# Spreading the routing steps of a tiled attention loop, and transposing expert blocks two ahead

## What was changed

The slot table `PLANS` has new numbers. For batches 0 to 3 the transposes move from slot 9 to 13, the gate matmuls from 10 to 17, the ranks from 18 to 25 (batch 3: 23), the sends from 22 to 29 (batch 3: 25). The later batches have tables of their own. `LATE` is one batch lower, so batch 5 has its plain halves and low halves on VectorE and its transposes in the XSWAP bank. The ranks of batches 0 to 2 are written into the XT bank, beside the gate words, instead of into `attb`, and those of batch 3 into the X16 bank; `window_read` holds the next uses of the XT bank until ScalarE has read it. The special early places of `gate_out` and `ranks_out` at `u == 1` and of `ranks` ahead of the convolution go. VectorE takes the routing steps batch by batch. In the expert stage the block rows are transposed two blocks ahead, into three buffers instead of two; ScalarE copies them after the second of a block's four GELUs instead of ahead of the first, and TensorE transposes behind the first layer's matmuls.

```diff
@@ -96,7 +96,8 @@
 
 BATCH = [(2 * b, 2) for b in range(NG // 2 - 1)] + [(NG - 2, 1), (NG - 1, 1)]
 NB = len(BATCH)
-LATE = NG // 2 - 2
+LATE = NG // 2 - 3
+WINDOWS = 3
 
 
 def stats_slot(b):
@@ -105,28 +106,33 @@
 
 
 
-STEADY = dict(norm=(1, 2, 3), halves=(4, 5, 6, 7), low=(6, 8), turned=9, xs=10, gate=10, gate_out=11, logits=11, top=(13, 13),
-              index=(13, 14), classes=(15, 16), tanh=17, weights=18, ranks=18, ranks_out=19, place=21, send=(22, 23, 24, 25, 26, 27, 28, 29))
-PLANS = {b: STEADY for b in range(4)}
-PLANS[4] = dict(norm=(1, 2, 3), halves=(4, 5, 6, 7), low=(6, 8), turned=9, xs=10, gate=10, gate_out=11, logits=11, top=(12, 12),
-                index=(13, 13), classes=(14, 14), tanh=15, weights=15, ranks=15, ranks_out=15, place=16, send=(17, 17, 18, 18, 19, 19, 20, 20))
-PLANS[5] = dict(norm=(1, 1, 1), halves=(2, 2, 3, 3), low=(3, 4), turned=5, xs=6, gate=6, gate_out=6, logits=7, top=(7, 8),
-                index=(8, 9), classes=(9, 9), tanh=10, weights=10, ranks=10, ranks_out=11, place=11, send=(13, 13, 14, 14, 15, 15, 16, 16))
-PLANS[6] = dict(norm=(1, 1, 1), halves=(2, 2, 3, 3), low=(3, 4), turned=4, xs=5, gate=5, gate_out=5, logits=5, top=(6, 6),
-                index=(6, 6), classes=(7, 7), tanh=7, weights=7, ranks=8, ranks_out=8, place=9, send=(9, 9, 10, 10, 11, 11, 12, 12))
-PLANS[7] = dict(norm=(1, 1, 1), halves=(2, 2), low=(3,), turned=3, xs=4, gate=4, gate_out=4, logits=4, top=(5,),
-                index=(5,), classes=(5, 5), tanh=5, weights=5, ranks=6, ranks_out=6, place=7, send=(9, 9, 9, 9))
-PLANS[8] = dict(norm=(1, 1, 1), halves=(2, 2), low=(2,), turned=2, xs=3, gate=3, gate_out=3, logits=3, top=(4,),
+STEADY = dict(norm=(1, 2, 3), halves=(5, 6, 7, 8), low=(6, 8), turned=13, xs=14, gate=17, gate_out=18, logits=20, top=(21, 21),
+              index=(21, 22), classes=(22, 23), tanh=24, weights=25, ranks=25, ranks_out=26, place=29,
+              send=(29, 30, 31, 32, 33, 34, 35, 36))
+PLANS = {b: STEADY for b in range(2)}
+PLANS[2] = dict(STEADY, send=(29, 30, 30, 31, 31, 32, 32, 33))
+PLANS[3] = dict(STEADY, classes=(22, 22), tanh=23, weights=24, ranks=23, ranks_out=23, place=24, send=(25, 25, 26, 26, 27, 27, 28, 28))
+PLANS[4] = dict(norm=(1, 2, 3), halves=(5, 6, 7, 8), low=(6, 8), turned=13, xs=14, gate=15, gate_out=15, logits=16, top=(16, 16),
+                index=(17, 17), classes=(18, 18), tanh=19, weights=19, ranks=19, ranks_out=19, place=20, send=(20, 20, 21, 21, 22, 22, 23, 23))
+PLANS[5] = dict(norm=(1, 1, 1), halves=(2, 3, 4, 5), low=(4, 6), turned=8, xs=8, gate=9, gate_out=9, logits=10, top=(10, 11),
+                index=(11, 11), classes=(12, 12), tanh=13, weights=13, ranks=13, ranks_out=14, place=14, send=(15, 15, 15, 16, 16, 16, 17, 17))
+PLANS[6] = dict(norm=(1, 1, 1), halves=(2, 2, 3, 3), low=(3, 4), turned=5, xs=5, gate=6, gate_out=6, logits=6, top=(6, 6),
+                index=(7, 7), classes=(7, 7), tanh=8, weights=8, ranks=8, ranks_out=9, place=9, send=(10, 10, 11, 11, 12, 12, 13, 13))
+PLANS[7] = dict(norm=(1, 1, 1), halves=(2, 2), low=(3,), turned=4, xs=4, gate=5, gate_out=5, logits=5, top=(5,),
+                index=(5,), classes=(6, 6), tanh=6, weights=6, ranks=7, ranks_out=7, place=7, send=(9, 9, 9, 9))
+PLANS[8] = dict(norm=(1, 1, 1), halves=(2, 2), low=(2,), turned=3, xs=3, gate=3, gate_out=3, logits=3, top=(4,),
                 index=(4,), classes=(4, 4), tanh=4, weights=4, ranks=5, ranks_out=5, place=5, send=(6, 6, 6, 6))
 
 
+def parts(b, step, g, u):
+
+    slots = PLANS[b][step]
+    return [k for k, slot in enumerate(slots if isinstance(slots, tuple) else (slots,)) if stats_slot(b) + slot == 4 * g + u]
+
+
 def due(step, g, u):
 
-    for b in range(NB):
-        slots = PLANS[b][step]
-        for k, slot in enumerate(slots if isinstance(slots, tuple) else (slots,)):
-            if stats_slot(b) + slot == 4 * g + u:
-                yield b, k
+    return [(b, k) for b in range(NB) for k in parts(b, step, g, u)]
 
 
 PAIR_OF = list(itertools.combinations(range(E), 2))
@@ -255,10 +261,10 @@
         ob0 = SLOTS * ROW
         ob = zf[:, ob0:ob0 + LANES * C].rearrange("p (s c) -> p s c", s=LANES)
         xt0 = ob0 + LANES * C
-        xtt = zf[:, xt0:xt0 + P].bitcast(F16).rearrange("p (s n) -> p s n", s=2)
+        xtt = zf[:, xt0:xt0 + 3 * C].bitcast(F16).rearrange("p (s n) -> p s n", s=3)
         af = aa[:].rearrange("p b a t -> p (b a t)")
         hh = af[:, 0:2 * 4 * P].rearrange("p (s q n) -> p s q n", s=2, q=4)
-        wcur = (records(x_sb[:].rearrange("p t c -> p (t c)"), 0, 4) + records(zf, xt0 + P, 2) + records(af, 2 * 4 * P, 3)
+        wcur = (records(x_sb[:].rearrange("p t c -> p (t c)"), 0, 4) + records(zf, xt0 + 3 * C, 2) + records(af, 2 * 4 * P, 3)
                 + records(bd[:].rearrange("p b t k j -> p (b t k j)"), 0, 2) + records(rowb[:].rearrange("p t r -> p (t r)"), 0, 10))
         RING = len(wcur)
         SENT_FROM = RING - 10
@@ -384,8 +390,12 @@
         def rt_bank(b):
             return turn[XT] if b < LATE else turn[XSWAP]
 
-        def rank_bank(b):
-            return attb if b < 4 else turn[X16]
+        def gate_words(b):
+            return rt_bank(b)[:, 0:TG * BATCH[b][1] * 2 * E]
+
+        def rank_words(b):
+            n = TG * BATCH[b][1] + 1
+            return turn[XT][:, P:P + n * CLS] if b < WINDOWS else turn[X16][:, 0:n * CLS]
 
         hidb = [[banks[0], banks[1]], [banks[5], banks[6]]]
         xtb = [banks[2], banks[3]]
...
@@ -706,13 +716,6 @@
             def body(g):
                 nxt = sh(g, 1)
                 for u in range(TG):
-                    if u == 1:
-                        for b, k in due("gate_out", g, u):
-                            if b < LATE:
-                                gate_out(b)
-                        for b, k in due("ranks_out", g, u):
-                            if b < 4:
-                                ranks_out(b)
                     if real(nxt):
                         if u == 1:
 
@@ -787,29 +790,28 @@
                     for b, k in due("xs", g, u):
                         second_xs(b)
                     for b, k in due("gate_out", g, u):
-                        if b >= LATE or u != 1:
-                            gate_out(b)
+                        gate_out(b)
                     for b, k in due("halves", g, u):
                         token_halves(b, k)
                     for b, k in due("tanh", g, u):
                         gate_tanh(b)
                     for b, k in due("ranks_out", g, u):
-                        if b >= 4:
-                            ranks_out(b)
+                        ranks_out(b)
             steps(body, -1, LAST)
 
             def rows_t(j):
 
                 wait(act, xt3_done, j + 1)
-                wait(act, hid_done, 2 * (j - 1))
-                nc.scalar.copy(xtt[:, j % 2], half(xtb[j % 2])[:, 0:P]).then_inc(xt3_ready, 1)
+                wait(act, hid_done, 2 * (j - 2))
+                nc.scalar.copy(xtt[:, j % 3], half(xtb[j % 2])[:, 0:P]).then_inc(xt3_ready, 1)
 
             rows_t(0)
+            rows_t(1)
             for j in range(BLOCKS):
-                if j + 1 < BLOCKS:
-                    rows_t(j + 1)
                 wait(act, ffn2_done, j - 1)
                 for q in range(4):
+                    if q == 2 and j + 2 < BLOCKS:
+                        rows_t(j + 2)
                     x, k = q // 2, q % 2
                     wait(act, hid_done, 2 * j + x + 1)
                     nc.scalar.activation(hh[:, j % 2, q], hidb[j % 2][x][:, k * P:(k + 1) * P], ACT.Gelu, scale=1.0 / (XS * WS),
@@ -1100,24 +1102,24 @@
                     if is_step(g, 2) and u == 2:
                         rsqrt(3, QT, NT)
 
-                    for b, k in due("halves", g, u):
+                    for b in range(NB):
                         if b >= LATE:
-                            plain_halves(b, k)
-                    for b, k in due("low", g, u):
-                        if b >= LATE:
-                            low_half(groups(b)[k])
-                    for b, k in due("place", g, u):
-                        positions(b)
-                    for b, k in due("logits", g, u):
-                        gate_logits(b)
-                    for b, k in due("top", g, u):
-                        top_two(b, k)
-                    for b, k in due("index", g, u):
-                        top_index(b, k)
-                    for b, k in due("classes", g, u):
-                        classes(b, k)
-                    for b, k in due("weights", g, u):
-                        weights(b)
+                            for k in parts(b, "halves", g, u):
+                                plain_halves(b, k)
+                            for k in parts(b, "low", g, u):
+                                low_half(groups(b)[k])
+                        for k in parts(b, "logits", g, u):
+                            gate_logits(b)
+                        for k in parts(b, "top", g, u):
```

(65 more changed lines are left out.)

## What the kernel has to compute

```python
def conv_ref(x):                       # x is the normed input
    q, k, v = conv1x1(x, w_q), conv1x1(x, w_k), conv1x1(x, w_v)      # 8 heads of 32
    local_out = conv3x3(v, w_local) + b_local
    attn = softmax(einsum('bhid,bhjd->bhij', windows8x8(q), windows8x8(k)) * SCALE)
    out = from_windows(einsum('bhij,bhjd->bhid', attn, windows8x8(v))) + local_out
    return conv1x1(out, w_out) + b_out

def ffn_ref(xf):                       # 8 experts, hidden size 256
    top_w, top_i = top_k(xf @ Wg + bg, 2)
    w_dense = sum(one_hot(top_i, 8) * softmax(top_w)[..., None], axis=1)
    return sum(w_dense[:, e:e+1] * (gelu(xf @ W1[e] + b1[e]) @ W2[e] + b2[e]) for e in range(8))

x = x + conv_ref(_ln_c(x))
t = tokens(x)
t = t + ffn_ref(_ln_t(t))
```

## Where the time went without the edit

| | before |
|---|---|
| median of 3 runs | 583.63 us |
| lowest, highest | 581.39, 593.18 us |
| profiled execution, its own time | 579.0 us |
| its span | 576.9 us |
| mean granted TensorE clock | 0.897 |
| PE busy | 459.6 us (80%) |
| DVE busy | 380.5 us (66%) |
| ACT busy | 359.2 us (62%) |
| POOL busy | 315.5 us (55%) |

### Its profile

One profiled execution on the slowest core, in us unless ns is written; L12 is line 12 of the kernel. 1 busy time (PEld: TensorE's weight loads), 2 busy tenths in 40 slices (PEclk: granted clock), 3 DMA queues, 4 the chain that ended last, 5 costly groups with the idle time before them and its releaser, 6 DMA issues.

```text
span 576.9 us, 12892 instructions
## 1 busy us (share of the span) xinstructions
PE 459.6 (80%) x4081; PEld 342.2 (59%) x4081; DVE 380.5 (66%) x1273; ACT 359.2 (62%) x948; POOL 315.5 (55%) x486
## 2 busy tenths in 40 slices
PE   5999899988978978978975877520059999999981
PEld 5476565655645645545543554210059999999981
DVE  4898988666756964965953767445416876777760
ACT  3566776864935945844854733322047999999980
POOL 4044346535435555845756335777715667767662
PEclk9999999999989988988996988655558999999996
DMA  9638000000000000000000000110121222222210
GB/s 242 139 67 173 2 1 1 2 1 1 2 2 1 6 10 11 15 16 10 16 15 10 7 16 10 39 38 33 57 68 43 65 62 70 76 68 76 69 27 0
DMA packets 36169, 22.58 MB, mean 39 GB/s; under 512 B 13536, under 2 KB 33755, under 8 KB 36104
## 3 DMA queue, kind: packets, MB, share of 16 engines
q1 hardware_dynamic: 30312, 14.77, 11.1%
q0 software_dynamic: 4960, 6.72, 3.5%
q10 hardware_dynamic: 832, 0.28, 0.2%
HBM read 12.94 MB, written 9.27 MB: 38 GB/s over the span
## 4 chain that ended last, share of the span: by engine, by line
PE 45%; DVE 18%; POOL 13%; issue 13%; ACT 6%; DMA 1%; SPq 0%; POOLq 0%; ACTq 0%; DVEq 0%
PE bank L1478 14%; PE bank L1464 7%; PE bank L1321 5%; PE bank L1348 5%; POOL rows_hbm L580 5%; PE bank L1423 4%; DVE mx L1014 4%; DVE sm L1022 3%; DVE bd L1036 3%; POOL pn L594 3%; PE bank L1412 2%; DVE sc L1017 1%; ACT aa L734 1%; ACT xn L651 1%; POOL vp L552 1%
## 5 line engine op out<-in xcount | busy, mean ns | idle before, releaser
L594 POOL TENSOR_TENSOR pn<-pe_,rs 128x256 f32<-128x256 f32 x128 | 77.4, 625 | 169.0 <-DVE rs L1025 162.3
L616 POOL DMA_INDIRECT out<-zs x91 | 90.9, 998 | 56.9 <-issue 30.0
L741 ACT ACTIVATE pe_<-sc 128x512 f32<-128x512 f32 x64 | 40.5, 632 | 69.0 <-DVE sc L1017 68.9
L1014 DVE TENSOR_REDUCE mx<-bank 128x8 f32<-128x512 f32 x64 | 43.9, 685 | 57.6 <-PE bank L1321 57.0
L1321 PE MATMUL bank<-bd,aa 128*64 128x128 f32 x1024 | 74.7, 291 | 3.3 <-ACT aa L734 3.2
L580 POOL DMA_INDIRECT rows_hbm<-rowb,posu x64 | 65.0, 1016 | 19.0 <-issue 19.0
L1321 PEld LDWEIGHTS bank<-bd,aa 128*64 128x64 f32 x1024 | 58.3, 143 | 21.6 <-issue 8.9
L1423 PE MATMUL bank<-pt,bt 128*128 128x256 f32 x256 | 67.8, 388 | 3.2 <-ACT zs L754 3.2
L1174 DVE SCALAR_TENSOR_TENSOR zs<-bank,zs 128x64 f32<-128x64 f32 x91 | 25.7, 282 | 41.9 <-PE bank L1478 38.3
L1423 PEld LDWEIGHTS bank<-pt,bt 128*128 128x128 f32 x256 | 44.8, 195 | 7.0 <-ACT pt L749 3.4
L649 ACT ACTIVATE rowb<-rowb,nm,rstd 128x64 f16<-128x64 f32 x64 | 27.3, 444 | 31.0 <-POOL nm L564 31.0
(11 more groups left out here) (245 smaller groups left out, 1097.2 us busy)
## 6 DMA issues: line engine op xcount, KB each, us to landing
zs<-rows_hbm SPq DMA_DIRECT2D x91, 66.0 KB, 1.8
wloc<-in_L_conv_w_local SPq DMA_DIRECT2D x2, 1152.0 KB, 9.3
rows_hbm<-zrow SPq DMA_DIRECT2D x1, 1914.0 KB, 14.8
x_sb<-in_x SPq DMA_DIRECT2D x3, 512.0 KB, 9.9
out<-zs POOLq DMA_INDIRECT x91
wloc<-in_L_ffn_W SPq DMA_DIRECT2D x2, 512.0 KB, 6.7
rows_hbm<-rowb,posu POOLq DMA_INDIRECT x64, 2.3
wrec<-in_w2b SPq DMA_DIRECT2D x1, 520.0 KB, 5.1
```

The source lines that it names most:

```text
L594: ins = nc.gpsimd.tensor_tensor(pn[:, v % 2, :].rearrange("p (a y k c) -> p a k y c", a=PAIRS, k=2, c=WSZ)[:, :, k], pe_[:, v % 2].rearran ...
L616: nc.gpsimd.indirect_dma_start(out=out, out_offset=bass.IndirectOffsetOnAxis(ap=idx_j, axis=0), in_=ob[:, j % LANES], in_offset=None, boun ...
L1014: nc.vector.tensor_reduce(mx[:, v % 2], src, axis=AX.X, op=ALU.max).then_inc(mx_ready, 1)
```

## On the chip

| | before | after |
|---|---|---|
| median of 10 runs | 580.49 us | 539.31 us |
| lowest, highest | 577.02, 593.18 us | 536.36, 545.49 us |
| profiled execution, its own time | 579.0 us | 540.14 us |
| its span | 576.9 us | 538.1 us |
| mean granted TensorE clock | 0.897 | 0.917 |

A forecast was written before the change was run, and what follows sets the result against it. The prediction took TensorE to limit the attention loop and ScalarE to hold the expert stage. Loop waits and clock -29, later sends +5, expert stage -2 summed to -26 us: 558 us, range 545 to 576.

The forecast's parts named there:

- The waits would go: Attention loop: TensorE's routing waits, 37 us together, nearly all vanish for batches 0 to 4; 0.7 of them counted.
- The clock: Attention loop: TensorE's granted clock falls less often, giving about 3 us.
- The rate gap: Attention loop: 4.5 us a tile before routing, 6.1 us with routing interleaved, about 46 us over 30 tiles.
- The convolution's bank: Attention loop: ranks leave the convolution's accumulator bank, so its 4.6 us wait for the rank copy should go.
- The later sends: Behind the last attention tile: 41 instead of 37 GpSimd sends, 1.32 us each, cost 4 to 5 us.
- The expert stage: Expert stage: ScalarE's copy and four GELUs hold the 1.45 us period; earlier transposes save about 2 us over 91 blocks.
- The strongest way to the other side: Shared-bank windows create new waits, the loop gains nothing and the tail grows: 592 us; chance of slower 0.04.

## Looking back

### Why the prediction was right in direction and too small

The kernel became 41 us faster (580.5 to 539.3 us, ratio 0.929); the spans of the profiled executions differ by 38.8 us. In these the attention loop gave 43.4 us, as the last attention tile is reached at 314.3 instead of 357.7 us, and the tail behind it took 5.6 us back. The forecast was 26 us less, counted from the 583.6 us of three runs to 558 us, so 3 of the 19 us between 558 and 539.3 lie in the starting point. The main cause is that TensorE no longer stops at the transposes and the gate matmuls of the routing. With the old distances of only these two steps put back into the new kernel, the last tile was at 350.4 us again, 36.1 us later, and the kernel took 574.8 us. The other parts of the change (the ranks' bank, VectorE's order batch by batch, batch 5 handled like the late ones, the later sends) thus account for the 7.3 us that are left of the 43.4; of these only the bank was tried alone.

TensorE's record from 60 us to the last attention tile, in four kernels: before the change, after it, with the old distances put back, and with the ranks alone put back into the convolution's bank. The columns are the window and its length, then busy us of PE, PEld, DVE, ACT and POOL, then TensorE's granted clock:

```profile
60.00:357.70 297.70, 251.50 (x1932) 160.18 (x1931) 208.74 (x632) 185.35 (x398) 156.03 (x276) 0.94 0.02 7
```

```profile
60.00:314.30 254.30, 239.59 (x1923) 154.17 (x1922) 206.49 (x599) 183.43 (x388) 150.52 (x270) 0.98 0.02 7
```

```profile
60.00:350.40 290.40, 251.65 (x1932) 159.30 (x1931) 208.79 (x604) 184.61 (x390) 150.95 (x273) 0.95 0.02 6
```

```profile
60.00:322.40 262.40, 242.12 (x1937) 154.85 (x1935) 208.52 (x603) 183.38 (x389) 150.49 (x272) 0.98 0.02 7
```

TensorE's idle time is the length less its busy time: 46.2 us before, 14.7 after, 38.7 with the old distances, 20.3 with the ranks back. Its busy time is 251.5, 239.6, 251.7 and 242.1 us for the same work. So the 43.4 us are 31.5 us of idle time and 11.9 us of the same matmuls running at a higher clock. The clock column agrees, within its rounding: 0.06 of 297.7 us less 0.02 of 254.3 us is 12.8 us.

Point by point:

- **The waits would go: right, and under-sized by 5 us.** The prediction took the 37 us that TensorE waited in routing steps (17.2 for the low half, 15.6 for the transposes' copy, 4.6 for the rank copy) and counted 0.7 of them, 26 us, because the other engines would use up the rest. These waits all went, TensorE's other waits in the loop rose from 8.6 to 14.7 us, and its idle time fell by 31.5 us, 0.84 of the 37. ScalarE and VectorE did not become the new limit: VectorE was busy 127.8 of 152 us in the routing stretch, up from 118.6 of 182.
- **The clock: the step that failed most.** The prediction gave 3 us to a clock that falls less often, with no row behind the size. It was 11.9 us, the largest miss of the sum. The trace of before had the price: after a pause of 3.8 us the granted clock was 0.50 for about 3.4 us, and from 164 to 346 us the mean was 0.91. The deficit there is (1 - 0.91) x 182 = 16 us of full-speed work; after the change (1 - 0.97) x 152 = 5 us of it are left. When TensorE was given matmuls without use to do in these waits, the old kernel's clock in the loop rose from 0.91 to 0.98 and its last tile came 7.5 us sooner (575.4 us in all, ratio 0.989). That the clock has a price of its own is shown by this; the 11.9 us are read from TensorE's busy time, and how they split over single pauses is not shown.
- **The rate gap: near the result by luck.** The prediction took 60 to 164 us as free of routing, 4.5 us a tile, read a gap of 46 us from the 6.1 us a tile behind it, and counted 29. The loop's 43.4 us lie near the 46, but not because the gap closed. The fast stretch was not undisturbed: it held waits of 1.5 and 3.2 us, and with TensorE busy 101 instead of 96 of those 104 us, 25 tiles instead of 23 pass there now, 4.2 us each. The routing stretch still takes 152/30 = 5.1 us a tile, as TensorE is busy 4.7 us a tile in it and 4.0 us without routing: part of the gap is work.
- **The convolution's bank: right, and small.** The prediction counted the convolution's one wait for the copy of the ranks out of its bank, 4.6 us. With the ranks alone put back in it, the last tile was 8.1 us later and the kernel 0.6% slower by the ratios, whose intervals overlap; three convolutions waited, 9.3 us together.
- **The later sends pay some back: right.** Forecast were 4 to 5 us for 41 instead of 37 sends behind the last attention tile; measured 41 sends at 1.32 us, and 5.6 us more from the last tile to the first block of the experts. The last send starts 61.3 us behind the last attention tile in both kernels with the old table (before, and before with the waits filled) and 66.7 to 66.9 us behind it in all four with the new one.
- **The expert stage: the reason was wrong, the cost of it small.** ScalarE was said to hold the period of 1.45 us, so that moving its copy would give 2 us. (The gaps in its rows, 1.45 - 0.27 - 1.14 = 0.04 us, would have made 3.6 us over 91 blocks, not 2.) With the copy between GELUs ScalarE has slack (busy 111 instead of 119 of 137 us), and the period stayed at 1.45 us. TensorE is busy 124 of 137 us with either order, and from 440 to 540 us before the change 100 of 100 us at a granted clock of 1.00: it had been the limit all along. With the old order put back the kernel took 540.8 us, the same by its interval.
- **The strongest way to the other side came only in small.** New waits were feared around the bank that the transposes', gate's and ranks' results share with a matmul of the loop, with TensorE blocked behind ScalarE and the whole gain gone (592 us). That matmul showed no wait before and waits 5.7 us now. Its longest wait, 4.1 us, is for ScalarE's copy of its operand, which stood behind a routing step that itself waited 5.0 us for GpSimd's statistics of the second norm.

The sum that would have held is -31.5 (idle) -11.9 (clock) +5.6 (tail) -1.0 (expert stage) = -38.8 us, the difference of the two spans.

### What to carry to other kernels

Price a wait of TensorE as its own length plus the half-clock work behind it, and read the second part from the clock column of fine slices right after the wait. Do it wait by wait, as some have no such part; over this loop it was more than a third of the first (11.9 against 31.5 us). When two stretches of the same loop run at different rates, look first whether the faster one is free of the suspected waits, and split the gap into TensorE's busy and idle time a tile, since only the idle part and the half clock can go. Where two engines are both busy through a period, look in fine slices for the one that is never idle: giving the other slack gains nothing.

### What the runs showed that was not expected

- Matmuls whose results nobody reads made the old kernel 1.1% faster (575.4 us, ratio 0.989, interval 0.983 to 0.995): they kept the granted clock at 0.98.
- The start of the expert stage depends on the clock's state. After the tail, in which the mean clock was 0.57 (0.60 in the other kernel), the first 14.1 us of the expert stage ran at a mean of 0.59 after the change, and at 0.85 with the old distances put back:

```profile
385.90:400.00 14.10, 13.48 (x105) 13.03 (x106) 4.88 (x17) 9.51 (x33) 2.99 (x4) 0.59 0.29 69
```

```profile
421.90:436.00 14.10, 13.26 (x143) 12.64 (x144) 7.06 (x25) 12.11 (x43) 4.95 (x5) 0.85 0.28 71
```

The second kernel did 143 matmuls there instead of 105, and its whole expert stage took 149.2 instead of 152.1 us. Its program for that stage is the same. After the change TensorE was busy without a break from 387 us on and still had a granted clock of 0.50 up to 397 us; with the old distances it was busy from 423 us on and the clock was back at 1.00 at 426 us. What decides it was not tried.
